# Scaling and result of an attention chunk six steps later, and the shift parts of GpSimd one to three additions later

## What was changed

Scaling and result of a chunk were done 24 and 25 steps after its last step; both are now done in the 31st, in this order, behind the reduction of that step. That is the step in which TensorE has the z task of the following chunk. The store of a chunk and the length of the tail follow `OUT_LAG`. ScalarE's seven pieces of `scale_conv` for the next pair move by one step each, the last by five, and the second accumulating DMA of x follows two additions later. GpSimd does the two subtractions of each shift one to three additions later, and the sync engine sends the shift out in step 10 instead of 9 behind its task.

```diff
-SCALE_LAG = PV_LAG + 6
-OUT_LAG = PV_LAG + 7
+
+SCALE_LAG = OUT_LAG = Z_LAG + 25
 TAIL = OUT_LAG + 6
 RING = 3
...
-X2_STEPS = [1, 3, 9, 11, 13, 15, 31]
-X2_BEHIND = [(0, 10, 0, 4), (1, 8, 4, 7)]
+X2_STEPS = [2, 8, 10, 12, 14, 16, 36]
+X2_BEHIND = [(0, 10, 0, 4), (1, 10, 4, 7)]
...
-SHIFT_MID, SHIFT_OUT = 5, 9
+SHIFT_MID, SHIFT_OUT = 5, 10
...
-SHIFT_BEHIND = [(1, 6, 4, 6), (0, 0, 3, 5), (0, 1, 4, 6), (0, 2, 1, 3), (0, 3, 4, 6), (0, 4, 4, 6), (0, 5, 4, 6)]
+SHIFT_BEHIND = [(1, 6, 5, 8), (0, 0, 4, 7), (0, 1, 5, 8), (0, 2, 2, 5), (0, 3, 5, 8), (0, 4, 5, 8), (0, 5, 5, 8)]
```

## The computation

```python
# x: 32 x 64 x 56 x 56, float32
h = batch_norm(bin_conv3x3(x, w_a), gamma_a, beta_a)
h = batch_norm(bin_conv3x3(h, w_b), gamma_b, beta_b)
x = x + h
xf = x.reshape(b, c, n)                       # n = 3136, c = 64
q = einsum('oc,bcn->bon', Wq, xf) + bq        # 8 rows
k = einsum('oc,bcn->bon', Wk, xf) + bk        # 8 rows
v = einsum('oc,bcn->bon', Wv, xf) + bv        # 64 rows
att = softmax(einsum('bcn,bcm->bnm', q, k), axis=-1)
out = gamma[0] * einsum('bcm,bnm->bcn', v, att) + x
```

## Baseline

| what | value |
|---|---|
| time, median of 3 runs | 4672.07 us (4670.31 to 4675.95) |
| profiled execution, its own time | 4673.85 us |
| its span | 4672.1 us |
| TensorE matmuls, busy | 4334.8 us, 93% |
| VectorE, busy | 3580.6 us, 77% |
| ScalarE, busy | 3147.0 us, 67% |
| GpSimd, busy | 3750.2 us, 80% |
| mean granted TensorE clock | 0.981 |
| stretch 600 to 4500 us: TensorE / VectorE / ScalarE / GpSimd busy | 3703.6 / 3138.5 / 2640.7 / 3430.6 of 3900 us |

### Its profile

One profiled execution on the slowest core, in us unless ns is written; L12 is line 12 of the kernel. 1 busy time (PEld: TensorE's weight loads), 2 busy tenths in 40 slices (PEclk: granted clock), 3 DMA queues, 4 the chain that ended last, 5 costly groups with the idle time before them and its releaser, 6 DMA issues.

```text
span 4672.1 us, 124111 instructions
## 1 busy us (share of the span) xinstructions
PE 4334.8 (93%) x53224; PEld 1680.0 (36%) x53224; DVE 3580.6 (77%) x3800; ACT 3147.0 (67%) x3914; POOL 3750.2 (80%) x2016
## 2 busy tenths in 40 slices
PE   7886999999999999999999999999999999999998
PEld 4552333333333333333333333333333333333333
DVE  3556787878878777878878787877878787887873
ACT  7873666666666666666666666666667666666665
POOL 0003888889888888889888888988888888988887
PEclk9996999999999999999999999999999999999999
DMA  9651201111111101111120111111110111111000
GB/s 257 167 164 29 43 14 38 27 35 32 35 30 24 40 17 38 27 35 30 29 36 16 39 25 39 27 35 30 28 37 14 38 27 35 32 28 30 16 14 18
DMA packets 172568, 195.73 MB, mean 42 GB/s; under 512 B 95120, under 2 KB 157680, under 8 KB 169840
## 3 DMA queue, kind: packets, MB, share of 16 engines
q1 hardware_dynamic: 167696, 163.69, 14.7%
q0 software_dynamic: 4320, 24.09, 3.0%
HBM read 110.64 MB, written 49.99 MB: 34 GB/s over the span
## 4 chain that ended last, share of the span: by engine, by line
PE 72%; DVE 13%; ACT 7%; issue 4%; DMA 3%; POOL 1%; SPq 0%; ACTq 0%; POOLq 0%; DVEq 0%
PE bank L746 36%; PE ring L714 12%; PE ring L729 10%; PE ring L701 9%; DVE maxes L1019 6%; DVE sums L1046 3%; DVE xbuf L1051 3%; ACT big L914 2%; PE ring L683 2%; DMA xbuf<-in_x 2%; ACT sums L799 1%; ACT qk L799 1%; ACT values L799 1%; PE ring L689 1%; ACT big L805 1%
## 5 line engine op out<-in xcount | busy, mean ns | idle before, releaser
L1019 DVE TENSOR_REDUCE maxes<-ring 128x2 f32<-128x896 f32 x2800 | 3024.9, 1090 | 814.7 <-PE ring L714 706.1
L589 POOL TENSOR_TENSOR sums<-sums,big 128x896 f32<-128x896 f32 x1568 | 3341.1, 2131 | 99.0 <-ACT big L914 0.5
L914 ACT ACTIVATE big<-ring 128x896 f32<-128x896 f32 (+1 forms) x2800 | 2560.4, 916 | 801.5 <-PE ring L729 755.9
L746 PE MATMUL bank<-big,values 64*64 64x448 f32 x22400 | 2595.2, 538 | 12.9 <-DVE sums L1041 12.9
L729 PE MATMUL ring<-qk 51*64 51x448 bf16 x11200 | 1029.3, 357 | 176.0 <-DVE maxes L1019 169.0
L714 PE MATMUL ring<-qk 48*64 48x448 bf16 x11200 | 1056.4, 368 | 60.0 <-DMA qk<-part_rows 25.9
L746 PEld LDWEIGHTS bank<-big,values 64*64 64x64 f32 x22400 | 806.2, 134 | 222.2 <-DVE sums L1041 35.1
L714 PEld LDWEIGHTS ring<-qk 48*64 48x64 bf16 x11200 | 320.4, 104 | 1073.6 <-ACT big L914 988.6
L729 PEld LDWEIGHTS ring<-qk 51*64 51x64 bf16 x11200 | 321.7, 104 | 1052.5 <-DVE maxes L1019 706.0
L701 PE MATMUL ring<-big,ones 128*32 128x448 f32 x4032 | 444.7, 542 | 0.0
L898 ACT ACTIVATE big<-ring 128x448 f32<-128x448 f32 x112 | 60.8, 543 | 461.6 <-PE ring L701 461.6
(11 more groups left out here) (88 smaller groups left out, 1562.6 us busy)
## 6 DMA issues: line engine op xcount, KB each, us to landing
xbuf<-in_x SPq DMA_DIRECT2D x17, 1568.0 KB, 11.2
big<-inverse_rows SPq DMA_DIRECT2D x224, 112.0 KB, 3.0
out<-xbuf SPq DMA_DIRECT2D x112, 224.0 KB, 2.0
xbuf<-in_x POOLq DMA_DIRECT2D x15, 896.0 KB, 7.8
conv_rows<-big SPq DMA_DIRECT2D x16, 784.0 KB, 5.6
big<-conv_rows SPq DMA_DIRECT2D x15, 784.0 KB, 4.4
xbuf<-in_x POOLq DMA_DIRECT2D x15, 672.0 KB, 8.3
qk<-part_rows SPq DMA_DIRECT2D x96, 98.0 KB
```

The costliest lines, as they stand in the source:

```text
L589: nc.gpsimd.tensor_tensor(acc, sl[0] if n == 0 else acc, sl[-1], ALU.add).then_inc(pool_added, 1)
L746: m = nc.tensor.matmul(banks[h][CH * b:CH * b + CH, 0:CW], v[parity(p)][keys, j, CH * b:CH * b + CH], probs[keys, j, b, :], start=(j == 0) ...
L914: nc.scalar.activation(slot(j, rows), ring[slot_of("score", p, s)][0:rows, :, 0:CW], ACT.Exp).then_inc(exp_done, 1)
L1019: nc.vector.tensor_reduce(maxes[0:rows, :, j, c], ring[slot][0:rows, :, 0:CW], AX, ALU.max).then_inc(reduced, 1)
```

## Measured

The kernel now needs 4.4% less time.

The changed kernel takes 4466.02 us (median of 4 runs, 4462.6 to 4471.76) against 4671.19 us before (median of 4 runs too): 205 us less, a ratio of 0.956 with a 95% interval of 0.9544 to 0.9577. That lies inside the range, 34 us under the predicted 4500 us.

The account below looks back on a forecast made before the run. In the attention part TensorE sets the time, waiting only for ring banks VectorE has not reduced. About 150 us of 169 us of waits plus some 20 us from VectorE's lighter load: 4672 - 170 gives about 4500 us, between 4455 and 4575 us.

Parts of the forecast that it names:

- 169.0 us of TensorE's idle time: Before the score matmuls (L729), waits for maxima of L1019, 1.5 us a chunk, put down to scaling and result between VectorE's reductions.
- 150 us for the 169 us of idle time: Before the score matmuls (L729), about 150 us of the 169 us of idle time was to go.
- The second term: In steps paced by VectorE, its lighter load should also take a little, some 20 us.
- Their 2.9 us fit into 4.06 us.: In the z task's step, scaling and result fit VectorE's 4.06 us of idle time, so should cost the reductions nothing.
- That takes waits off GpSimd, which is not on the path.: At the shift subtractions, later parts remove GpSimd's waits of 2.94 and 1.32 us; this matters only as room.
- GpSimd, whose 36 us a chunk leave a floor close below.: In each chunk of about 38 us, GpSimd's some 36 us of work may keep the time higher than forecast.
- The way to a slower kernel: Shift rows reach the next chunk's first scores late: 1.2 us in each of 112 chunks, 4805 us; slower had chance 0.06.

## Afterwards

### Why the prediction was right on the direction and the range, and where it erred

**What bounded the kernel.** The prediction read 169.0 us of TensorE's idle time as waits for a bank of PSUM (score tiles and the tiles that VectorE reduces take turns in a ring of them) that VectorE had not reduced yet, and put them down to scaling and result of each chunk. That held. The main cause of the 205 us is that these two instructions left the space between the reductions and went into the step in which TensorE sums exponentials for some 4 us (the z task) and VectorE had stood idle. TensorE's waits for the reductions before its score matmuls fell from 169.0 to 2.1 us. With the change made but for GpSimd's shift parts the kernel took 4443.5 us, 225 us less than before; with ScalarE's moved pieces alone it took 4664.92 us, no difference; with the two instructions together in step 28 instead of 31 it took 4896.08 us, 227 us more than before. With two reductions of 0.6 us each in place of the two, in their old steps, the kernel took 4465.42 us, the changed kernel's time, so their length there was the price.

**The size.** The prediction took 150 us for the 169 us of idle time, and 20 us because VectorE's load was to become lighter. Measured by the two traces, the idle time before the score matmuls fell by 162.5 us, and TensorE's busy time by 43.9 us. The second term was mis-sized, an allowance with no row behind it, and its reason failed too: VectorE became busier by 208 us. A part of the 43.9 us can be read from the trace of the kernel before, whose score matmuls at 2008.10 us had waited 1.09 us for a reduction:

```profile
2005.68 0.38 PE L729 MATMUL ring<-qk 51*64 51x448 bf16 x4 [0.85 <-DVE maxes L1019]
...
2009.26 0.36 PE L729 MATMUL ring<-qk 51*64 51x448 bf16 x4
```

From 2005.68 to 2008.10 is 2.42 us, which is 1.33 us without the wait; the next step took 1.16 us. So a wait cost a step about 0.17 us more than itself. With 171 such waits before and 7 after, that is an estimate of 28 us. The rest was not taken apart.

**"Their 2.9 us fit into 4.06 us."** This step failed. In their new place the two take 1924 and 2441 ns, 4.4 us together, more than the 4.06 us in which VectorE had stood idle. It did no harm because the next reduction is only some 0.3 us late in the chunk that was looked at, and the ring bears that; the prediction had not counted on the ring. That the failure of this step did not show in the time was luck. The sum of durations measured in another place was no measure of what they take here, since much of such a duration is waiting for GpSimd: the shortest scaling in the changed kernel took 0.68 us. With both instructions cut to 8 of 448 columns, in their old steps, they still took a mean of 933 and 1247 ns.

**"That takes waits off GpSimd, which is not on the path."** The waits went: 242.8 us before the first part of the shifts fell to 76.2 us and 206.3 us before the second to 0.5 us. But that the path does not feel it was wrong. With GpSimd's parts alone moved the kernel took 4619.25 us, 50 us less than before, and by its trace that is because the result then met GpSimd's additions at a better moment: it took 1156 ns instead of 1511. Together with scaling, which took 34 ns more, that saves 36 us of VectorE's time between reductions, and TensorE's waits for the reductions fell from 169.0 to 131.5 us.

**"GpSimd, whose 36 us a chunk leave a floor close below."** This was a misreading. GpSimd's busy time before is 3750.2 us, which is 33.5 us for each of the 112 chunks. A floor of 36 us a chunk behind some 430 us of convolutions would be 4462 us, and with scaling and result moved but GpSimd's shift parts left as they were, the kernel took 4443.5 us.

**The way to a slower kernel.** The prediction feared that the rows with the shift of the exponents, which go through DRAM, would come late to the next chunk's scores. That happens, but rarely: 8 waits of TensorE in the trace of the changed kernel, 10.6 us in all. Sync queue of the changed kernel, start, duration and issue, around the longest of them:

```profile
2204.83 0.72 SPq L450 DMA_DIRECT2D shift_rows<-shift  x2
2212.99 0.56 SPq L454 DMA_DIRECT2D qk<-shift_rows  x2
```

GpSimd's queue just before it, and TensorE after it:

```profile
2204.27 0.89 POOL L576 DMA_DIRECT2D xbuf<-in_x  x1
```

```profile
2210.57 0.36 PE L729 MATMUL ring<-qk 51*64 51x448 bf16 x4
...
2214.68 0.59 PE L729 MATMUL ring<-qk 51*64 51x448 bf16 x4 [2.73 <-DMA qk<-shift_rows]
...
2216.92 0.59 PE L729 MATMUL ring<-qk 51*64 51x448 bf16 x4
...
2219.16 0.59 PE L729 MATMUL ring<-qk 51*64 51x448 bf16 x4
...
2221.08 0.36 PE L729 MATMUL ring<-qk 51*64 51x448 bf16 x4
```

Two transfers of at most 3 KB each were sent 0.6 us after GpSimd's accumulating transfer of 896 KB, and the copy back, which waits for them, went out only 8.2 us later. TensorE stood for 2.73 us, and then three steps of matmuls took 0.59 us where 0.36 is usual; the granted clock of 2211.5 to 2220 us was 0.64, so the lower of the two levels in much of it. These four steps lasted 10.5 us (2210.57 to 2221.08); steps of 1.2 us would have made 4.8 us.

How long the sync queue waited for such transfers, in the kernel before, in the changed one, in the one that has the whole change but for GpSimd's shift parts, and in the kernel before with two short reductions in place of scaling and result:

```profile
SPq L454 <- DMA shift_rows<-shift: 211.7, 112, 6.7
...
SPq L454 <- DMA shift_rows<-shift: 201.2, 112, 7.4
...
SPq L454 <- DMA shift_rows<-shift: 140.0, 112, 1.8
...
SPq L454 <- DMA shift_rows<-shift: 202.8, 112, 6.4
```

The third kernel has no wait over 1.8 us and was 22.5 us faster than the changed one. By the traces its idle time before the score matmuls is 10.7 us shorter and TensorE's busy time 8.3 us; from the first score matmul to the last it is 15 us faster. In the changed kernel 11 of the 112 waits are over 3 us, and each of these shifts was sent within 1.1 us of one of GpSimd's 30 accumulating transfers; in the third kernel none was sent less than 1.9 us away from one. But the collision is no product of the new shift times alone, and alone it costs little: the first and the fourth kernel, with the old shift times, have 15 such waits each, and TensorE waited only 4.3 and 1.5 us for shift rows there. So by these traces it took the collision and the later sending together.

The shift parts, worth 50 us by themselves, cost 22.5 us once scaling and result were in the z task's step. They also made scaling longer there, 1924 ns against 1377, but TensorE's waits for the reductions are 2.1 us in both kernels, so the 22.5 us did not come that way. That the collision is the reason was read from the traces; no run took it away alone in the changed kernel.

### What to carry to other kernels

Here the work of an engine that paces another did best in the step in which the other has a long task of its own; the same two instructions, three steps earlier, made the kernel 4.9% slower than it was, in place of 4.4% faster. Before trusting a duration, compare it over many places in the trace: scaling swung between 0.7 and 2.6 us in the kernel before, which was the sign that it held a wait, and moving it, or moving the engine it waited for, changed it. Two halves of one change should be timed apart: the second half here, GpSimd's shift parts, took 50 us off by itself and added 22.5 us to the first.

### What the runs showed of the hardware

In these traces VectorE's instructions with two tensors in SBUF wait for GpSimd's addition that is under way. It shows best where they were cut to 8 columns and left in their old steps; GpSimd's addition and VectorE's result there:

```profile
2039.06 2.08 POOL L589 TENSOR_TENSOR sums<-sums,big 128x896 f32<-128x896 f32 x1
...
2039.93 1.24 DVE L1051 SCALAR_TENSOR_TENSOR xbuf<-sums,small,xbuf 128x8 f32<-128x8 f32 x1
```

The addition ends at 2041.14 and the result at 2041.17. In the changed kernel, GpSimd's timeline (three additions from 2223.02, which took 7.09 us) beside VectorE's:

```profile
2223.02 7.09 POOL L589 TENSOR_TENSOR sums<-sums,big 128x896 f32<-128x896 f32 x3
```

```profile
2225.04 0.68 DVE L1046 SCALAR_TENSOR_TENSOR sums<-sums,col,big 128x448 f32<-128x448 f32 x1
2225.76 2.40 DVE L1051 SCALAR_TENSOR_TENSOR xbuf<-sums,small,xbuf 128x448 f32<-128x448 f32 x1
```

The first addition, of some 2.1 us, ends at about 2225.1, and the scaling that starts then takes 0.68 us; the result, right behind it, finds the next addition begun and takes 2.40 us. GpSimd pays too: three additions of 2.09 us, the median, would be 6.3 us. The additions took a mean of 2131 ns in the kernel before and in the changed one, and 2097 ns where VectorE had two reductions in place of the two instructions. An instruction with one input in PSUM and one in SBUF (the combination, L1041) took a mean of 625 ns in every kernel here, and the reductions with one SBUF input took a mean of 608 ns each, 599 to 621 ns.

The Trainium skill, page "SBUF — State Buffer", section "Who interferes with whom", states that an instruction of VectorE with two SBUF inputs contends with one of GpSimd that reads SBUF, that the port pair which the two share is an exclusive lock, and that `tensor_reduce` on trn2 never contends. The traces agree: 8 columns with two SBUF inputs took 933 and 1247 ns, full reductions 608 ns.
